# A fused block of two attentions and eight experts: eight stages in place of five, and no loop over the attention tiles

**Profiler page.** How to read it: one execution, slowest core, us unless ns; L and a number is a source line. 1 busy time by engine, 2 the same in 40 slices (tenths; PEclk the granted TensorE clock), 3 DMA queues, 4 the chain that set the end, 5 groups by cost and what they waited for, 6 DMA issues and landing times.

```text
span 592.0 us, 12872 instructions
## 1 busy us (share of the span) xinstructions
PE 502.7 (85%) x4773; PEld 402.3 (68%) x4773; DVE 461.4 (78%) x836; ACT 393.2 (66%) x720; POOL 190.3 (32%) x130
## 2 busy tenths in 40 slices
PE   2457798899889889889988977768999999999994
PEld 2226677677767677767767866655888888888882
DVE  1697878787887888888888765417888998998997
ACT  3455667776776787777677665538776777677763
POOL 2355546536445454654645431203000000000000
PEclk9996999898998999999999888979999999999997
DMA  6900000000000000000000000002610060060030
GB/s 197 312 10 11 15 14 10 7 16 11 7 14 13 0 13 13 0 13 13 13 0 0 0 1 1 2 1 60 142 35 2 1 151 10 0 139 21 0 71 18
DMA packets 20968, 20.08 MB, mean 34 GB/s; under 512 B 6485, under 2 KB 14354, under 8 KB 20930
## 3 DMA queue, kind: packets, MB, share of 16 engines
q1 hardware_dynamic: 20090, 19.28, 13.0%
q0 software_dynamic: 128, 0.20, 0.2%
q10 hardware_dynamic: 720, 0.20, 0.1%
HBM read 18.56 MB, written 1.11 MB: 33 GB/s over the span
## 4 chain that ended last, share of the span: by engine, by line
PE 59%; DVE 15%; issue 11%; POOL 10%; ACT 4%; DMA 1%; ACTq 0%; DVEq 0%; POOLq 0%
PE ps_q L841 7%; PE ps_q L842 7%; PE ps_q L843 7%; PE ps_t L853 6%; PE ps_y L916 6%; POOL x_sh L377 6%; PE ps_s L932 5%; POOL x_sh L374 4%; DVE x_log L691 3%; DVE x_mx L706 3%; PE ps_s L842 2%; PE ps_s L843 2%; PE ps_t L842 2%; PE ps_t L843 2%; PE ps_s L841 2%
## 5 line engine op out<-in xcount | busy, mean ns | idle before, releaser
L783 DVE TENSOR_TENSOR hid_lo<-hid,hid_hi 128x512 fp32r<-128x512 f32 x128 | 90.0, 706 | 19.7 <-ACT hid_hi L559 17.3
L377 POOL TENSOR_TENSOR x_sh<-x_sh,x_rs 128x1024 f32<-128x1024 f32 x16 | 34.2, 2140 | 81.5 <-DVE x_rs L630 81.5
L551 ACT ACTIVATE hid<-ps_s,cols 128x512 f32<-128x512 f32 x64 | 44.0, 689 | 23.3 <-PE ps_s L843 21.0
L551 ACT ACTIVATE hid<-ps_t,cols 128x512 f32<-128x512 f32 x64 | 44.1, 689 | 21.5 <-PE ps_t L843 21.5
L841 PE MATMUL ps_q<-hid_hi,w_hi 128*128 128x512 f32 x128 | 50.9, 398 | 0.4 <-DVE hid_lo L783 0.3
L842 PE MATMUL ps_q<-hid_lo,w_hi 128*128 128x512 f32 x128 | 50.7, 396 | 0.0
L843 PE MATMUL ps_q<-hid_hi,w_lo 128*128 128x512 f32 x128 | 50.4, 394 | 0.0
L853 PE MATMUL ps_t<-cst,x_sh 128*128 128x128 f32 x128 | 20.5, 311 | 32.5 <-POOL x_sh L377 32.5
L841 PE MATMUL ps_q<-wqkv_hi,a_hi 128*128 128x512 f32 x96 | 45.1, 470 | 2.8 <-DVE a_qk L639 2.8
L408 POOL TENSOR_TENSOR y_v<-y_mv,eps 128x4 f32<-128x4 f32 x3 | 0.6, 200 | 145.8 <-DVE y_mv L753 145.8
L395 POOL TENSOR_TENSOR a_qT<-a_qT,qk_scale 128x1024 f32<-128x1024 f32 x16 | 30.4, 1897 | 41.5 <-ACT a_qT L511 41.5
(11 more groups left out here) (175 smaller groups left out, 1428.1 us busy)
## 6 DMA issues: line engine op xcount, KB each, us to landing
gate_rows<-gates_dram SPq DMA_DIRECT2D x32, 256.0 KB, 6.6
w_whole<-in_L_ffn_w_dram SPq DMA_DIRECT2D x1, 2048.0 KB, 10.4
x_in<-in_x_dram SPq DMA_DIRECT2D x16, 64.0 KB, 1.8
m_in<-in_mask_BxSxS_if_dram SPq DMA_DIRECT2D x32, 32.0 KB, 2.5
c_in<-in_ctx_dram SPq DMA_DIRECT2D x15, 64.0 KB, 1.9
out_dram<-y_all SPq DMA_DIRECT2D x3, 256.0 KB, 2.5
wqkv_whole<-in_L_ffn_Wq_dram SPq DMA_DIRECT2D x1, 512.0 KB, 3.9
wqkv_whole<-in_L_ffn_Wk_dram SPq DMA_DIRECT2D x1, 512.0 KB, 4.8
```

The costliest lines, as they stand in the source:

```text
L377: pool.tensor_tensor(x_pn[:, :, :], x_p[:, :, :], x_rs[:, :].unsqueeze(2).to_broadcast([P, 2 * C, S]), ALU.mult).then_inc(s["x_probs"], 1)
L551: act.activation(hid[:, k % RING, :], hid_bank(k), ACT.Gelu_apprx_tanh, bias=cols[:, ROW_B1 + k:ROW_B1 + k + 1]).then_inc(hid_done, 1)
L783: dve.tensor_tensor(hid_lo[:, k % RING, :], hid[:, k % RING, :], hid_hi[:, k % RING, :].bitcast(F32), ALU.subtract).then_inc(lo_done, 1)
```

**Timings so far.**

| what | before |
|---|---|
| median of 3 runs | 595.99 us |
| profiled execution, its time / its span | 593.83 us / 592.0 us |
| TensorE (PE) busy | 502.7 us, 85% |
| VectorE (DVE) busy | 461.4 us, 78% |
| ScalarE (ACT) busy | 393.2 us, 66% |
| GpSimd (POOL) busy | 190.3 us, 32% |
| granted TensorE clock, share of full | 0.959 |

**Reference program.**

```python
def layer(x, ctx, mask, g_xattn, g_ffn, ...):
    # cross attention: 16 heads of 8, 64 queries by 64 keys in each of 32 sequences
    q, k, v = layernorm0(x) @ Wq.T + bq, ctx @ Wk.T + bk, ctx @ Wv.T + bv
    p = softmax(where(mask == 0, -1e9, q k^T / sqrt(8)))
    x = x + tanh(g_xattn) * ((p v) @ Wo.T + bo)
    # self attention: 16 heads of 64, causal, q and k of unit length
    h = layernorm0(x) * ln_g + ln_b
    q, k, v = l2norm(h @ Wq) * q_scale, l2norm(h @ Wk) * k_scale, h @ Wv
    out = softmax(causal(10 * q k^T)) v @ Wo
    h = layernorm(out)                       # 128 wide
    gate = softmax(h @ gate_w + gate_b)      # 8 experts, all of them computed
    moe = sum_e gate[e] * (gelu(h @ w1[e] + b1[e]) @ w2[e] + b2[e])
    return x + tanh(g_ffn) * layernorm(moe)
```

**Patch.** The first phase now has eight stages in 23 steps, all written out. The order inside each engine's list is new. The two attention sequences are the same in mathematics, and these operations differ:

- The probabilities of the cross attention are no longer normalized before their transposes. Eight more matmuls give the sums (`v_mask` by `x_pT`) beside the weighted values, and VectorE takes the reciprocal of 128x128 sums and multiplies the 128x128 result. The sum over 128x1024 on VectorE and the 128x1024 multiplication on GpSimd go.
- The mask is an addend made by GpSimd (128x128) and added by VectorE; the fill of 128x1024 on GpSimd and the predicated copies go.
- The scores of the cross attention are four matmuls over 64 rows and 256 columns in place of two over 128 rows and 512 columns, and the masked keys are half as wide.
- The masked queries, the high parts (copies) and the low parts (differences) of the two normalized 128x128 tiles move from ScalarE and VectorE to GpSimd. The value bias is folded into the output bias once.
- The projection of v goes to `ps_t` and not to `ps_q`. `x1` is computed once and not twice. Splitting the weights is spread over other steps.

The diff, cut to its core (the new order of the lists of ScalarE, VectorE and TensorE is left out where the operations are the same):

```diff
...
         def run_tiles(eng, body):
 
-
-
-            first = (LAGS + 1) // 2 * 2
-            for t in range(first):
-                body(t, t % 2, t)
-            with eng.Fori(first // 2, TILES // 2) as j:
-                body(2 * j, 0, None)
-                body(2 * j + 1, 1, None)
-            for t in range(TILES, TILES + LAGS - 1):
+            for t in range(TILES + LAGS - 1):
                 body(t, t % 2, t)
...
-        LAGS = 5
+        LAGS = 8
...
-                n, at = counts(pool, t, p, (0, 1, 2, 3))
+                n, at = counts(pool, t, p, (0, 1, 2, 3, 4, 5, 7))
+                if has(static, 7):
+                    done(pool, "b_scaled", n[7], alone=True)
+                    pool.tensor_copy(h_hi[:, bass.ts(t - 7, P)], b_hT[:, :]).then_inc(s["h_high"], 1)
+                if static == 1:
+                    pool.wait_ge(setup_cols, 6)
                 if has(static, 1):
-
-                    pool.wait_ge(inputs_in[at[1]], inputs_of(pool, t, 1, at[1]))
+                    hold(pool, inputs_in[at[1]], inputs_of(pool, t, 1, at[1]))
+                    done(pool, "x1_made", n[3])
                     pool.tensor_tensor(x_keep[:, at[1], :], x_in[:, at[1], :], tg_bo[:, :], ALU.add).then_inc(s["x_biased"], 1)
-                    done(pool, "x_maxed", n[1])
-                    pool.tensor_tensor(x_sh[:, :, :], x_log[:, :, :], x_mx[:, :].unsqueeze(2).to_broadcast([P, 2 * C, S]),
-                                       ALU.subtract).then_inc(s["x_shifted"], 1)
-                    done(pool, "x_sum_inv", n[1])
-                    pool.tensor_tensor(x_pn[:, :, :], x_p[:, :, :], x_rs[:, :].unsqueeze(2).to_broadcast([P, 2 * C, S]),
-                                       ALU.mult).then_inc(s["x_probs"], 1)
-                if has(static, 0):
-
-                    done(pool, "xk_copied", n[0])
-                    pool.tensor_tensor(xk_m[:, :, :, :], xk_T[:, :, :].unsqueeze(2).to_broadcast([P, 2, C, S]),
-                                       pair_mask.unsqueeze(1).unsqueeze(3).to_broadcast([P, 2, C, S]),
-                                       ALU.mult).then_inc(s["xk_masked"], 1)
-                if has(static, 3):
-                    done(pool, "b_sum_inv", n[3])
+                if has(static, 7):
+                    done(pool, "h_high", n[7], alone=True)
+                    pool.tensor_tensor(h_lo[:, bass.ts(t - 7, P)], b_hT[:, :], h_hi[:, bass.ts(t - 7, P)].bitcast(F32),
+                                      ALU.subtract).then_inc(s["h_low"], 1)
+                if has(static, 5):
+                    done(pool, "b_sum_inv", n[5])
                     pool.tensor_tensor(b_pn[:, :, :], b_p[:, :, :], b_rs[:, :].unsqueeze(2).to_broadcast([P, 2 * C, S]),
                                        ALU.mult).then_inc(s["b_probs"], 1)
-                if has(static, 0):
-
-                    pool.memset(flat(x_log), NEG).then_inc(s["x_filled"], 1)
-                if has(static, 2):
-
-                    done(pool, "q_copied", n[2])
+                if has(static, 4):
+                    done(pool, "q_copied", n[4])
                     pool.tensor_tensor(a_qT[:, :, :], a_qT[:, :, :], qk_scale[:, :].unsqueeze(2).to_broadcast([P, C, P]),
                                        ALU.mult).then_inc(s["q_scaled"], 1)
+                if has(static, 3):
+                    done(pool, "a_scaled", n[3], alone=True)
+                    pool.tensor_copy(a_hi[:, at[3], :], a_hT[:, :]).then_inc(s["a_high"], 1)
+                    done(pool, "a_high", n[3])
+                    pool.tensor_tensor(a_lo[:, at[3], :], a_hT[:, :], a_hi[:, at[3], :].bitcast(F32), ALU.subtract).then_inc(s["a_low"], 1)
+                if has(static, 2):
+                    done(pool, "x_maxed", n[2])
+                    pool.tensor_tensor(x_sh[:, :, :], x_sh[:, :, :], x_mx[:, :].unsqueeze(2).to_broadcast([P, 2 * C, S]),
+                                       ALU.subtract).then_inc(s["x_shifted"], 1)
+                if static == 1:
+                    pool.wait_ge(setup_cols, 4)
+                if has(static, 1):
+                    done(pool, "xk_copied", n[1])
+                    pool.tensor_tensor(xk_m[:, :, :, :], xk_T[:, :, :].unsqueeze(2).to_broadcast([P, 2, C // 2, S]),
+                                       half_mask[:, :].unsqueeze(1).unsqueeze(3).to_broadcast([P, 2, C // 2, S]),
+                                       ALU.mult).then_inc(s["xk_masked"], 1)
+                    done(pool, "xq_copied", n[1])
+                    pool.tensor_tensor(xq_m[:, :, :, :], xq_T[:, :, :].unsqueeze(2).to_broadcast([P, 2, 2, S]),
+                                       par_mask.unsqueeze(1).unsqueeze(3).to_broadcast([P, 2, 2, S]),
+                                       ALU.mult).then_inc(s["xq_masked"], 1)
+                if has(static, 0):
+                    hold(pool, inputs_in[at[0]], inputs_of(pool, t, 0, at[0]))
+                    pool.tensor_scalar(x_bias[:, at[0], :, :], m_in[:, at[0], :, :], 0.0, NEVER_X, ALU.is_equal,
+                                       ALU.mult).then_inc(s["x_mask_biased"], 1)
...
+                if has(static, 2):
+                    done(pe, "xq_masked", n[2])
+                    for b in range(2):
+                        for i in range(2):
+                            of = slice(i * S, (i + 1) * S)
+                            last = pe.matmul(ps_s[:, i, b * 4 * S:(b + 1) * 4 * S], xq_m[of, b, :, :].rearrange("p h q -> p (h q)"),
+                                             xk_m[of, b, :, :].rearrange("p c k -> p (c k)"), start=True, stop=True)
...
+            def x_block(c):
+
+                b, j = c // 4, c % 4
+                return (j // 2) * C + b * 4 + 2 * (j % 2)
...
+                if has(static, 2):
+                    done(pe, "x_exped", n[2])
+                    transposes(lambda c: x_sh[:, x_block(c):x_block(c) + 2, :].rearrange("p c k -> p (c k)")).then_inc(s["x_probs_turned"], 1)
...
                             for h in range(2):
-                                last = pe.matmul(ps_x[32 * j:32 * (j + 1), b * S:(b + 1) * S],
-                                                 xv_m[:, at[1], b, h, 32 * j:32 * (j + 1)], x_pT[:, b, j, h, :],
-                                                 start=(h == 0), stop=(h == 1))
+                                pe.matmul(ps_x[32 * j:32 * (j + 1), b * S:(b + 1) * S],
+                                          xv_m[:, at[2], b, h, 32 * j:32 * (j + 1)], x_pT[:, b, j, h, :],
+                                          start=(h == 0), stop=(h == 1))
+
+                    for h in range(2):
+                        for j in range(4):
+                            last = pe.matmul(ps_x[32 * j:32 * (j + 1), 2 * P:3 * P], v_mask[:, h, 32 * j:32 * (j + 1)],
+                                             x_pT[:, :, j, h, :], start=(h == 0), stop=(h == 1))
                     last.then_inc(s["x_weighted"], 1)
...
+                if has(static, 4):
+                    project(ps_t, 2, at[4]).then_inc(s["v_projected"], 1)
...
+                if has(static, 2):
+                    done(dve, "x_scored", n[2])
+                    for i in range(2):
+                        last = dve.tensor_tensor(x_sh[:, i * C:(i + 1) * C, :].rearrange("p (b c) k -> p b c k", b=2),
+                                                 ps_s[:, i, :].rearrange("p (b c k) -> p b c k", b=2, k=S),
+                                                 x_bias[:, at[2], :, :].unsqueeze(2).to_broadcast([P, 2, C // 2, S]), ALU.add)
+                    last.then_inc(s["x_masked"], 1)
...
+                if has(static, 2):
+                    done(dve, "x_weighted", n[2])
+                    dve.reciprocal(x_rs[:, :], ps_x[:, 2 * P:3 * P]).then_inc(s["x_sum_inv"], 1)
+                    done(dve, "x_sum_inv", n[2])
+                    dve.tensor_tensor(x_aT[:, :], ps_x[:, 0:P], x_rs[:, :], ALU.mult).then_inc(s["x_attended"], 1)
...
-                if has(static, 1):
-                    done(dve, "x_exped", n[1])
-                    dve.tensor_reduce(x_sum[:, :], x_p[:, :, :], AX_X, ALU.add).then_inc(s["x_summed"], 1)
-                    done(dve, "x_summed", n[1])
-                    dve.reciprocal(x_rs[:, :], x_sum[:, :]).then_inc(s["x_sum_inv"], 1)
...
-                    done(dve, "x_scored", n[0], alone=True)
-                    done(dve, "x_filled", n[0], alone=True)
-                    for b in range(2):
-                        last = dve.copy_predicated(x_log[:, b * C:(b + 1) * C, :], m_in[:, at[0], b, :].unsqueeze(1)
-                                                   .to_broadcast([P, C, S]), ps_s[:, b, :].rearrange("p (c k) -> p c k", k=S))
-                    last.then_inc(s["x_masked"], 1)
...
-                if has(static, 0):
-                    for h in range(2):
-
-                        last = act.activation(xq_m[:, :, h, :], ps_x[:, 0:P].rearrange("p (b q) -> p b q", b=2), ACT.Identity,
```

(173 more changed lines are left out.)

377 lines of the change are left out of this document (126 added, 251 removed).

**Estimate beforehand.** The prediction took a ring of waits through the normalization to bound the first phase, with TensorE the limit afterwards at 19.1 us a tile. Saving 1.6 us over 16 tiles gave 596 - 26 + 4 = 574 us, range 560 to 592 us.

**Effect.** The kernel now needs 7.5% less time.

The kernel takes 551.03 us, the median of four runs (549.17 to 552.48), beside 595.32 us (594.45 to 596.61) before, a ratio of 0.925 with a 95% interval of 0.921 to 0.929. It is faster by 44 us, about twice the 22 us that were forecast, and outside the range. The profiled execution of the kernel after took 552.41 us, its span is 550.6 us.

The account below looks back on a forecast made before the run.

Parts of the forecast that it names:

- a ring that set 20.73 us a tile: First phase's loop: normalization closes a cycle of waits through TensorE, VectorE, GpSimd and ScalarE; removal takes out 1.90 and 1.21 us.
- VectorE got lighter: First phase: VectorE, busy 17.4 us a tile, loses about 1.5 us, the sum less the new small operations.
- TensorE's limit: First phase after the change: TensorE bounds a tile at about 18.6 + 0.5 = 19.1 us, 1.6 us less than before.
- The 18.6 us: TensorE's busy time per tile in the loop before, taken from 44.94 of 50 us.
- perhaps giving a little back: Cross attention's scores over half the rows might shorten TensorE's work a little; no size given.
- The new sums: Eight small matmuls added on TensorE, put at 0.5 to 1 us from eight transposes' 1.09 us.
- the loop's register work: First phase: writing out the loop saves its register work, held too little to count.
- Fill and drain: Start and end of the first phase: shorter waits but three more steps, a net loss of 4 us.
- The forecast's rival: First phase: strict lists with single PSUM buffers make a new 20.7 us ring, plus three 5 us steps: 608 us; slower 0.09.

Follow-up runs that it names:

- the five-stage kernel: The kernel before the change, its first phase in five stages with a loop, normalizing the cross attention's probabilities before their transposes; 595.32 us.

**Why the forecast had the cause right and missed the size.**

**The main cause.** TensorE stood still for 2.6 us of every tile before, waiting mostly for GpSimd's normalization of the cross attention's probabilities, and it stands still for 0.3 us now. Its own work per tile also fell, from 18.2 to 17.1 us. These are one step of its timeline before, with the three stops, and then the stretch of one whole tile before and after (start:end, length, busy time of PE, PEld, DVE, ACT and POOL, clock, DMA share, GB/s):

```profile
240.84 1.09 PE L853 MATMUL ps_t<-cst,x_sh 128*128 128x128 f32 x8 [1.98 <-POOL x_sh L377]
...
255.51 0.33 PE L867 MATMUL ps_x<-cst,x_n 128*128 128x128 f32 x1 [0.42 <-DVE x_n L612]
...
258.52 1.16 PE L891 MATMUL ps_s<-b_pT,a_v 64*64 64x64 f32 x64 [0.25 <-issue]
```

```profile
240.84:261.57 20.73, 18.16 (x248) 14.88 (x248) 17.51 (x32) 15.31 (x33) 10.78 (x8) 1.00 0.04 9
...
211.75:229.10 17.35, 17.09 (x268) 14.41 (x269) 15.50 (x29) 14.07 (x29) 9.75 (x11) 1.00 0.05 14
```

A tile took 20.73 us and takes 17.35 us: 2.3 us of the 3.4 us are stops that are gone, and 1.1 us is less work. Over the 15 intervals from the first tile to the last this is 299.6 us against 252.0 us, and it carries all of the 41.4 us between the two profiled spans; the longer start takes 5.4 us back, and the experts stayed at 192 us.

**The wait was read rightly.** The forecast said that the normalization of the cross attention's probabilities (VectorE's sum, GpSimd's multiplication of 128x1024) closed a ring that set 20.73 us a tile. With it left out of the five-stage kernel the time fell by 3.2%, to 574.7 us, and with it put back into the eight-stage kernel the time rose from 551.0 to 643.9 us, with a wait of 4.2 us in every tile and a lower clock behind each. VectorE got lighter by 2.0 us a tile (17.51 to 15.50 us), where 1.5 us were estimated. The chain of the kernel after shows how tight the place is. ScalarE ends the exponential at 215.11 + 1.05 = 216.16 us, and the transposes begin at 216.21 us:

```profile
215.11 1.05 ACT L498 ACTIVATE x_sh<-x_sh 128x1024 f32<-128x1024 f32 x1
...
216.21 1.09 PE L848 MATMUL ps_t<-cst,x_sh 128*128 128x128 f32 x8
```

**It was not enough by itself, and the new order does the rest.** Without the normalization the five-stage kernel ran at 19.80 us a tile, not at the 18.2 us for which TensorE is busy, because a second wait of 1.0 us (the projection of k for VectorE's reading of q out of the single `ps_q`) came up at once. The eight-stage kernel with the old, slower placing of the self attention's scores runs at 18.30 us a tile, with TensorE busy for 18.04 us of it and no wait listed. So the lighter chain is worth 0.9 us a tile, and the deeper order, together with the operations moved off VectorE and ScalarE and the other changes on TensorE, another 1.5 us; the runs do not tell these apart. No run has five stages with the operations moved, or eight without.

**The step that failed is TensorE's price.** The forecast put TensorE's limit at 19.1 us a tile: its busy time of 18.6 us a tile plus 0.5 us for the sums by matmul. It is 17.35 us. The error of 1.75 us on 16 tiles is 28 us, more than the 23 us by which the forecast missed. Four things were in it.

- The 18.6 us were 44.94 us busy in a stretch of 50 us, scaled to a tile. Such a stretch holds 2.41 tiles but only two of the long stops, so it reads too busy. Over exactly one tile TensorE is busy for 18.2 us (18.16 us in the stretch shown above, 18.23 us in the tiles beside it), 0.4 us less.
- The new placing of the self attention's scores was not priced at all. The same 32 matmuls (64 records in the profile) went from 2.08 to 1.16 us. With the old placing put back the kernel took 564.9 us, 13.8 us more.
- The cross attention's scores over 64 rows in place of 128 went from 1.88 to 1.13 us, where the forecast said "perhaps giving a little back".
- The new sums cost 0.44 us, just under the 0.5 us that the forecast's sum used.

Together they are 2.1 us too much; against them stands the 0.3 us a tile in which TensorE still stops, which the forecast left out. That accounts for the 1.75 us to about 0.1 us.

TensorE's timeline of the kernel before, and then of the kernel after:

```profile
246.98 1.88 PE L932 MATMUL ps_s<-xk_m,xq_m 128*128 128x512 f32 x4
...
251.98 2.08 PE L965 MATMUL ps_s<-a_kT,a_qT 64*64 64x64 f32 x64
```

```profile
213.23 1.16 PE L938 MATMUL ps_s<-a_kT,a_qT 64*64 64x64 f32 x64
...
225.62 1.13 PE L887 MATMUL ps_s<-xk_m,xq_m 64*128 64x256 f32 x8
```

The matmuls are the same in count and in shape for the self attention. Before, heads that read rows 0 to 63 wrote PSUM partitions 0 to 63, and those that read rows 64 to 127 wrote partitions 64 to 127: two of the four combinations. Now all four are in use, and the time is not much over half. The Trainium skill says of this, in "TensorEngine Tiling (Array Packing)", section Tiling Modes, that in 64x64 mode the array is four tiles tied to SBUF and PSUM partitions, which can execute in parallel; the trace fits this with 2.08 against 1.16 us. It does not prove it, since the edit changes the banks as well: before, matmuls that read the two halves of the rows wrote the same PSUM bank, and now each half has a bank of its own. So has the product of weights and values, which took 1.16 us for 64 records before and after and also uses all four combinations. A conflict of the two halves over one bank would explain the same times, and no run here separates it from the partitions. Exchanging the order of issue alone changed nothing (552.2 us).

**The shorter matmuls pay only because the waits are gone.** The same new placing put into the kernel before moved nothing (ratio 0.999, 0.995 to 1.004), since the wait for the next tile's normalized rows grew from 0.42 to 1.35 us. In the kernel after it is worth 13.8 us. Tried in the old kernel alone, it would have looked worthless; the eight stages without it still reach 564.9 us.

**Two smaller terms.** The forecast held the loop's register work too little to count. Written out, the five-stage kernel gained 0.7% (0.3% to 1.1%), and the eight-stage kernel with its loop back took 555.3 us, 4 us more: a tenth of the gain, though the 95% intervals of the two overlap at their edges. And the forecast took the clock as given. In the kernel before, four of the 15 intervals were 22.0 to 22.2 us long, and the granted clock read 0.83 of full in the stretches from 110 to 120 us and from 320 to 330 us, each of which holds part of such an interval; at 114 us the row of a projection's matmul is 0.63 us long, where it is 0.40 us at full clock. In the kernel after every interval from the third to the twelfth is 17.3 to 17.4 us and the clock reads 1.00 in each 10 us from 110 to 310 us. At about 1.4 us each, four such intervals are some 5.5 us, an estimate from the intervals.

**Fill and drain** were forecast at a net loss of 4 us. The sign was right and the size was not. In the forecast's own terms, the span less 192 us of experts less 16 tiles at the steady rate, they are 68 us before and 81 us after, a net loss of 13 us. With TensorE's limit at 17.35 us the forecast's sum would have given 596 - 54 + 4 = 546 us, 5 us below what was measured, so the error in the limit is the one that put the result outside the range.

**The forecast's rival**, in which the strict lists and single buffers make a new ring of 20.7 us and three more steps come on top (608 us), did not come about: a tile takes 17.35 us. Its sum was off too, since 596 us and three steps of 5 us are 611 us and not 608 us.

**What to carry to other kernels.**

Price the engine that will become the limit over a whole number of tiles, as a round stretch can catch too few of its stops (18.6 us where 18.2 us was right). Then go through the diff for each matmul whose placing changes, even where count and shape stay. When a ring of waits is opened, look for the next one just behind it: a lighter chain gave 0.9 us a tile, and only the deeper order with the moved operations brought the stops from 2.6 to 0.3 us. Work taken off TensorE while another engine's ring set the pace showed nothing here, and 13.8 us once the waits were gone, so judge the two together.

**What the hardware showed that was not expected.**

- 32 small matmuls (64 records) on two of the four combinations of row half and PSUM half, with both row halves writing one bank, took 2.08 us. On all four, with a bank for each row half, they took 1.16 us, in either of two orders of issue. Combination and bank were not tried apart.
- With the normalization put back into the eight-stage kernel, a gap of 4.24 us in TensorE was followed by 6 us at 0.53 of full clock; eight transposes took 1.97 us there and 1.09 us at full clock. That made a wait of 4.2 us a tile cost 6.5 us (23.9 against 17.35 us). The Trainium skill, in "TensorE: Matmul & The Clock Gate", part 1 on the clock gate, gives the two levels as 1.2 and 2.4 GHz by how busy the array has been; the trace agrees, with 1.97 us behind the gap against 1.09 us.
- VectorE's reciprocal of 128x128 out of PSUM took 0.95 us, more than twice the 0.35 us of a scaled addition of the same size. It was off the path here.
